# Latents loop: a third buffer for the centred latents, and another order of the raises of the score tops

## Chip, cores, metric

One core of one Trainium2 chip. The metric is the device time of one execution, in microseconds. Before the change it is 3732.46 us, the median of three runs (3731.1 to 3738.72).

## What is computed

Four layers of cross attention and feed-forward networks over x [32, 56, 128] with a context of [32, 1500, 128]. The change touches the attention of the fourth layer (L3). There the residual stream gives the latents (56 queries per batch, 8 heads of 64), and keys and values come from the normalised context and the latents together, 1556 keys in all:

```python
def _L3_xattn_ref(x, latents, mask, ...):   # x: context, latents: layer-normed stream
    x = layer_norm(x, ln_x_w, ln_x_b)
    latents = layer_norm(latents, ln_l_w, ln_l_b)
    q = latents @ Wq
    kv = jnp.concatenate([x, latents], axis=1) @ Wkv
    k, v = jnp.split(kv, 2, axis=-1)
    q, k, v = map(to_heads, (q, k, v))
    q = l2norm(q) * q_scale
    k = l2norm(k) * k_scale
    sim = jnp.einsum('bhid,bhjd->bhij', q, k) * SCALE
    sim = jnp.where(full_mask, sim, max_neg)
    attn = jax.nn.softmax(sim, axis=-1)
    out = jnp.einsum('bhij,bhjd->bhid', attn, v)
    out = out.transpose(0, 2, 1, 3).reshape(b, m, INNER)
    return layer_norm(out @ Wo, ln_o_w, ln_o_b)
```

## The kernel before

The program is one core's instruction streams, written engine by engine (TensorE is `pe`, VectorE `dve`, ScalarE `act`, GpSimd `pool`), each engine working through its own list in order and waiting for counts of semaphores (`wait_ge`). `attention_latents` holds the loop over the 32 batches (B), from about 2440 to 3620 us of the span.

A batch's 1500 context keys are 12 tiles (KT) of 125 keys (KP) on partitions; a 13th tile holds its 56 latents as keys (T = 13). All scores of a tile are [125 keys, 448], for 8 heads x 56 queries. `SCORED` is the order of the scores: the latents' tile first (score 0), then tiles 0 to 11 (scores 1 to 12). So score i is tile i - 1.

The loop is a software pipeline. While batch b is weighed, batch b + 1 gets its keys' norms and its scores, and the context of batch b + 2 is turned:

- PE, in one pass for b: 13 `key_product`s of b + 1 (L2206 to L2208, three matmuls each), with `turn_maxima(b)` (L2236, four transposes of the joined top) behind the second of them and `spread_maxima(b)` behind the fifth; four `weigh`s of b (L2260); 13 `score_product`s of b + 1 (L2227 to L2229) into two PSUM banks in turn, with more `weigh`s among them, and behind scores 7, 8 and 9 a third of the transposes of context b + 2 (L2186), behind score 10 `turn_latents(b + 2)` (L2192); at last `weigh_latents(b)` (L2269), which reads `lat_N`, the latents of b with keys on partitions. A `score_product` i waits until scale i - 2 has freed its bank.
- DVE: `mix`, `maxima(b)` on the turned top, 13 `reduce_squares` (L2427), `invert_norms`, then for each score i of b + 1 `scale_scores` (L2453, for the latents' tile L2455), which reads PSUM and writes S. Among them the running maximum over keys, `top` [125, 2, 448]: `raise_top` (L2466) takes two tiles at a time, 896 columns, behind scores 5, 7, 9 and 11 and once more behind the last; `raise_by_latents` (L2471) behind score 8; `join_tops` (L2475) then joins the two halves. `center_latents(b + 2)` (L2492) stands ahead of the last scale; it writes `lat_N`, and with two buffers waits until `weigh_latents(b)` has read the one that it overwrites. `key_product(b + 2, 1)` waits for it, since it shares PSUM bank 1.
- ACT: squares of the keys (L2363), `take_shift` (L2382), 13 exponentials (L2386), then `normalize(b + 2)` (L2342, writes z) and `take_context` (L2354 writes xn, L2357 writes `xn_hi`).
- POOL: 13 additions of the shift to S (L2150), copies of queries, and three `split_context` (L2141): `xn_lo` = xn - `xn_hi`, 500 columns each, which wait for L2357.

`topped` counts the raises of a batch, NTOP of them; `turn_maxima` waits for all.

Of the kernel before, what the change touches and what calls it, by code (L numbers as in the profile page):

```python
# [16 lines left out]
ALU = mybir.AluOpType  # L17
# [3 lines left out]
B, SQ, D = 32, 56, 128  # L21
SK = 1500
KT = 12
# [17 lines left out]
HQ3 = H8 * SQ  # L41
# [1801 lines left out]
def attention_latents(nc, s, a):  # L1843
# [5 lines left out]
    with ExitStack() as ctx:  # L1849
        def sb(name, shape, dt=F32):  # L1850
            return ctx.enter_context(nc.sbuf_tensor(f"l3_{name}", shape, dt))
# [11 lines left out]
        bx_rows = sb("bx_rows", [SQ, D])  # L1863
# [208 lines left out]
        T = KT + 1  # L2072
# [4 lines left out]
        def space(name, shape, dt=F32):  # L2077
            return loop_space.enter_context(nc.sbuf_tensor(f"l3_{name}", shape, dt))
# [2 lines left out]
        xn_full = s.xn  # L2081
        xn_hi = [space(f"xn_hi{u}", [D, SK], F32R) for u in range(2)]
        xn_lo = [space(f"xn_lo{u}", [D, SK], F32R) for u in range(2)]
        lat_N = [space(f"lat_N{u}", [SQ, D]) for u in range(2)]
        squares = s.ctx_stats[:, :, :, :].rearrange("p b t k -> p (b t k)")[:, 0:4 * HID].rearrange("p (n c) -> p n c", n=4)
        norms = space("norms", [KP, T, H8])
        inv_norms = space("inv_norms", [KP, T, H8])
# [2 lines left out]
        S = [space(f"S{u}", [KP, T, HQ3]) for u in range(2)]  # L2090
        top = space("top", [KP, 2, HQ3])
# [12 lines left out]
                "raw_made", "S_made", "topped", "top_turned", "maxed", "diag_made", "spread_made", "shift_made",  # L2104
                "shifted", "exps_made", "weighed", "lat_weighed", "sums_made", "lat_mixed", "mixed_made", "inv_sums",
                "heads_made", "heads_taken", "y_made", "y_taken"))
        NTOP = KT // 2 + 1
        RAISED = {2: 0, 4: 1, 6: 3, 8: 4, 10: 5}
        SCORED = [KT] + list(range(KT))

        def rows(t):
# [63 lines left out]
        def _(pe):  # L2175
# [55 lines left out]
            def turn_maxima(b):  # L2231
                pe.wait_ge(topped, b * NTOP + NTOP)
                if b >= 2:
                    pe.wait_ge(y_taken, b - 1)
                for j in range(NP):
                    mm = nc.tensor.transpose(s.ps[0:2 * SQ, 4, j * KP:(j + 1) * KP], top[:, 0, j * 2 * SQ:(j + 1) * 2 * SQ],  # L2236
                                             s.ident[0:KP, 0:KP])
                mm.then_inc(top_turned, 1)
# [26 lines left out]
            def weigh_latents(b):  # L2265
                pe.wait_ge(exps_made, b * T + T)
                if b:
                    pe.wait_ge(heads_taken, b)
                nc.tensor.matmul(s.ps[:, 7, 0:HQ3], lat_N[b % 2][:, :], S[b % 2][0:SQ, KT, :], start=True, stop=True)\  # L2269
                    .then_inc(lat_weighed, 1)  # L2270

            def sums(b):
# [27 lines left out]
            for b in range(-1, B):  # L2300
# [28 lines left out]
                if b >= 0:  # L2329
                    weigh_latents(b)  # L2330
# [90 lines left out]
        def _(dve):  # L2421
            def reduce_squares(b, t):
                if t == 0 and b:
                    dve.wait_ge(root_made, b)
                r = rows(t)
                dve.wait_ge(squared, b * T + t + 1)
                nc.vector.tensor_reduce(norms[0:r, t, :], squares[0:r, (b * T + t) % 4, :].rearrange("p (h d) -> p h d", h=H8),  # L2427
                                        AX.X, ALU.add).then_inc(reduced, 1)

            def invert_norms(b):  # L2430
                dve.wait_ge(root_made, b + 1)
                nc.vector.tensor_scalar(inv_norms[:, :, :], inv_norms[:, :, :], L2_EPS, None, ALU.max).then_inc(inv_made, 1)
                dve.wait_ge(inv_made, b * 2 + 1)
                nc.vector.reciprocal(inv_norms[:, :, :], inv_norms[:, :, :]).then_inc(inv_made, 1)
                dve.wait_ge(inv_made, b * 2 + 2)

            def take_queries_lo(b):
                dve.wait_ge(G_taken, b + 1)
                nc.vector.tensor_tensor(G_lo[:, :], s.ps[:, 4, 0:HQ3], G_hi[:, :].bitcast(F32), ALU.subtract)\
                    .then_inc(G_lo_made, 1)  # L2440
# [17 lines left out]
            def raise_top(b, t):  # L2458

                dve.wait_ge(S_made, b * T + t + 3)  # L2460
                if t == 2 and b:
                    dve.wait_ge(top_turned, b)
                elif t > 2:
                    dve.wait_ge(topped, b * NTOP + RAISED[t])
                pair = S[b % 2][:, t:t + 2, :]
                nc.vector.tensor_tensor(top[:, :, :], S[b % 2][:, 0:2, :] if t == 2 else top[:, :, :], pair, ALU.max)\  # L2466
                    .then_inc(topped, 1)

            def raise_by_latents(b):
                dve.wait_ge(topped, b * NTOP + 2)  # L2470
                nc.vector.tensor_tensor(top[0:SQ, 1, :], top[0:SQ, 1, :], S[b % 2][0:SQ, KT, :], ALU.max).then_inc(topped, 1)  # L2471

            def join_tops(b):
                dve.wait_ge(topped, b * NTOP + NTOP - 1)
                nc.vector.tensor_tensor(top[:, 0, :], top[:, 0, :], top[:, 1, :], ALU.max).then_inc(topped, 1)  # L2475

            def maxima(b):
                dve.wait_ge(top_turned, b + 1)
                nc.vector.tensor_reduce(neg_max[:, :], s.ps[0:2 * SQ, 4, 0:NP * KP].rearrange("p (j k) -> p j k", j=NP),
                                        AX.X, ALU.max, negate=True).then_inc(maxed, 1)  # L2480
                dve.wait_ge(maxed, b + 1)
                if b:
                    dve.wait_ge(spread_made, b)
                nc.vector.tensor_tensor(diag[:, :, :], bcast(s.ident[0:2 * SQ, 0:2 * SQ], NP, 1),
                                        bcast(neg_max[:, :], 2 * SQ, 2), ALU.mult).then_inc(diag_made, 1)

            def center_latents(b):

                dve.wait_ge(lat_turned, b + 1)
                if b >= 2:  # L2490
                    dve.wait_ge(lat_weighed, b - 1)
                nc.vector.tensor_tensor(lat_N[b % 2][:, :], s.ps[0:SQ, 1, 0:D], bx_rows[:, :], ALU.subtract)\  # L2492
                    .then_inc(lat_made, 1)

            def mix(b):

                dve.wait_ge(weighed, b + 1)
                if b:
                    dve.wait_ge(heads_made, b)
                nc.vector.tensor_copy(mixed[:, :], s.ps[:, 6, 0:HQ3]).then_inc(mixed_made, 1)  # L2500

            def invert_sums(b):
                dve.wait_ge(sums_made, b + 1)
                if b:
                    dve.wait_ge(heads_taken, b)
                nc.vector.reciprocal(inv[:, :], s.ps[:, 7, 0:NP * SQ]).then_inc(inv_sums, 1)

            def take_heads(b):
                dve.wait_ge(inv_sums, b + 1)
                dve.wait_ge(heads_made, b + 1)  # L2510
                if b:
                    dve.wait_ge(y_made, b)
                nc.vector.tensor_tensor(heads[:, :, :].rearrange("p j q -> p (j q)"), s.ps[:, 7, NP * SQ:2 * NP * SQ],
                                        inv[:, :], ALU.mult).then_inc(heads_taken, 1)

            def take_output(b):
                dve.wait_ge(y_made, b + 1)
                nc.vector.tensor_scalar(latents[:, b * SQ:(b + 1) * SQ], s.ps[:, 4, 0:SQ], out_bias[:, 0:1], None, ALU.add)\
                    .then_inc(y_taken, 1)
# [4 lines left out]
            for b in range(-1, B):  # L2524
                if b >= 1:
                    mix(b - 1)
                if b >= 0:
                    maxima(b)
                for t in range(T):
                    if b + 1 < B:  # L2530
                        reduce_squares(b + 1, t)
                    if t == 6 and b >= 1:
                        invert_sums(b - 1)
                    if t == 8 and b + 1 < B:
                        take_queries_lo(b + 1)
                    if t == 11 and b >= 1:
                        take_heads(b - 1)
                if b + 1 < B:
                    invert_norms(b + 1)
                    for i in range(T):  # L2540
                        if i == KT and b + 2 < B:
                            center_latents(b + 2)
                        scale_scores(b + 1, i)
                        if i == 1 and b >= 1:
                            take_output(b - 1)
                        if i >= 5 and i % 2 == 1:
                            raise_top(b + 1, i - 3)
                        if i == 8:
                            raise_by_latents(b + 1)
                    raise_top(b + 1, KT - 2)  # L2550
                    join_tops(b + 1)
                elif b >= 1:
                    take_output(b - 1)
            mix(B - 1)
# [119 lines left out]
```

## Time and profile before

| | us |
|---|---|
| median of three runs | 3732.46 |
| span of the profiled execution, first to last instruction | 3750.7 |
| PE busy in it | 3321.1 |
| DVE busy in it | 2533.2 |
| ACT busy in it | 2094.4 |
| POOL busy in it | 1151.3 |

The profile comes from one execution, whose span is 18.2 us above the median of the timed runs. It lists for each engine what it ran, from when, how long, and how long the engine had idled before, with the instruction that ended the wait (the releaser). Matmuls are pipelined: their starts overlap the ends of those before.

### The profile page before, as it was taken

The numbers are of one execution on the slowest core, as the hardware profiler recorded it, in microseconds if no ns is written. First come the engines' busy times: TensorE is split into PE (matmuls) and PEld (weight loads), VectorE is DVE, ScalarE is ACT, GpSimd is POOL, SyncE is SP. The second block draws the span as 40 slices with busy tenths as digits, with TensorE's granted clock in tenths as the row PEclk, the third lists the DMA queues.
The fourth block names the chain that finished last, engine by engine and source line by source line (L and its number), as shares of the span: only waits on it lengthen the run. The fifth ranks groups of instructions, "written<-read, shape, count | busy, mean of one in ns | idle before, by whom it ended". The sixth has DMA issues, their size and how long they took to land. (4 is left out here: it accounts for less than half of the span.)

```text
span 3750.7 us, 96944 instructions
## 1 busy us (share of the span) xinstructions
PE 3321.1 (89%) x40742; PEld 2446.1 (65%) x40742; DVE 2533.2 (68%) x3627; ACT 2094.4 (56%) x3894; POOL 1151.3 (31%) x1140
## 2 busy tenths in 40 slices
PE   7876999999998569999999994689999999999989
PEld 5664777777777556777777762456666666666655
DVE  5844677777764347777777746577878787878751
ACT  4511566665654124666665644467776767676733
POOL 0034221221220442221221200155454545555530
PEclk9977999999999788999999996799999999999989
DMA  7735556655652335545545510100000000000000
GB/s 200 207 93 160 155 155 165 167 150 159 172 142 45 97 109 137 134 121 125 138 118 123 138 33 0 32 25 17 25 17 25 17 26 23 20 25 17 17 17 10
DMA packets 134105, 333.74 MB, mean 89 GB/s; under 512 B 56259, under 2 KB 78347, under 8 KB 133675
## 3 DMA queue, kind: packets, MB, share of 16 engines
q1 hardware_dynamic: 130539, 321.11, 32.5%
q8 instruction: 323, 5.29, 0.6%
q0 software_dynamic: 3136, 6.46, 0.5%
q14 instruction: 107, 0.88, 0.1%
HBM read 162.39 MB, written 17.17 MB: 48 GB/s over the span
## 5 line engine op out<-in xcount | busy, mean ns | idle before, releaser
L2150 POOL TENSOR_TENSOR l_S<-l_S,l_shift 125x448 f32<-125x448 f32 (+1 forms) x416 | 461.4, 1147 | 329.2 <-ACT l_shift L2382 326.7
L1466 ACT ACTIVATE L1a_probs<-ps 125x448 f32<-125x448 f32 x768 | 383.7, 544 | 203.5 <-PE ps L1366 190.1
L1466 ACT ACTIVATE L2a_probs<-ps 125x448 f32<-125x448 f32 x768 | 383.1, 544 | 203.8 <-PE ps L1366 190.5
L1499 DVE TENSOR_REDUCE L2a_chunk_max<-ps 112x1 f32<-112x1000 f32 x256 | 301.1, 1196 | 150.3 <-PE ps L1325 149.9
L1499 DVE TENSOR_REDUCE L1a_chunk_max<-ps 112x1 f32<-112x1000 f32 x256 | 300.9, 1196 | 136.6 <-PE ps L1325 136.1
L2363 ACT ACTIVATE ctx_stats<-ps 125x512 f32<-125x512 f32 (+1 forms) x416 | 248.3, 597 | 180.0 <-PE ps L2208 170.8
L2260 PE MATMUL ps<-l_S,l_z 125*128 125x448 f32 x768 | 344.1, 545 | 0.0
L2427 DVE TENSOR_REDUCE l_norms<-ctx_stats 125x8 f32<-125x512 f32 (+1 forms) x416 | 268.3, 676 | 77.7 <-ACT ctx_stats L2363 77.7
L2453 DVE SCALAR_TENSOR_TENSOR l_S<-ps,l_neg_cols,l_inv_norms 125x448 f32<-125x448 f32 x384 | 256.3, 680 | 81.4 <-PE ps L2229 76.8
L1325 PE MATMUL ps<-L1a_keys,L1a_queries 98*112 98x500 f32 x768 | 264.8, 427 | 46.8 <-DVE L1a_chunk_max L1499 20.7
L1325 PE MATMUL ps<-L2a_keys,L2a_queries 96*112 96x500 f32 x768 | 264.4, 427 | 47.0 <-DVE L2a_chunk_max L1499 20.3
L1270 POOL TENSOR_TENSOR L1a_k_lo<-L1a_k_full,L1a_k_hi 128x1000 fp32r<-128x1000 f32 x64 | 115.0, 1797 | 612.2 <-ACT L1a_k_hi L1423 609.7
L1366 PE MATMUL ps<-L2a_queries,L2a_keys 98*125 98x224 f32 x1536 | 296.2, 295 | 6.2 <-DMA L2a_queries<-L2a_max_lo 5.7
L1366 PE MATMUL ps<-L1a_queries,L1a_keys 100*125 100x224 f32 x1536 | 296.1, 295 | 5.7 <-DMA L1a_queries<-L1a_max_lo 5.1
L1270 POOL TENSOR_TENSOR L2a_k_lo<-L2a_k_full,L2a_k_hi 128x1000 fp32r<-128x1000 f32 x64 | 114.8, 1794 | 602.2 <-ACT L2a_k_hi L1423 599.7
L1366 PEld LDWEIGHTS ps<-L2a_queries,L2a_keys 98*125 98x125 f32 x1536 | 244.1, 189 | 67.3 <-issue 13.5
L1366 PEld LDWEIGHTS ps<-L1a_queries,L1a_keys 100*125 100x125 f32 x1536 | 244.3, 189 | 66.4 <-issue 13.5
L2386 ACT ACTIVATE l_S<-l_S 125x448 f32<-125x448 f32 (+1 forms) x416 | 222.4, 571 | 8.5 <-POOL l_S L2150 8.1
L2141 POOL TENSOR_TENSOR l_xn_lo<-xn,l_xn_hi 128x500 fp32r<-128x500 f32 x96 | 143.8, 1510 | 243.8 <-ACT l_xn_hi L2357 243.7
L2227 PE MATMUL ps<-l_G_hi,l_xn_hi 128*125 128x448 f32 x384 | 206.3, 537 | 8.0 <-DVE l_S L2455 5.4
L2206 PE MATMUL ps<-l_wk_hi,l_xn_hi 128*125 128x512 f32 x384 | 180.3, 470 | 5.5 <-ACT ctx_stats L2363 1.2
L1382 PE MATMUL ps<-L1a_probs,L1a_v 125*9 125x56 f32 x12288 | 176.9, 214 | 1.5 <-issue 1.5
(494 smaller groups left out, 7100.9 us busy)
## 6 DMA issues: line engine op xcount, KB each, us to landing
L1a_keys<-L1a_k_hi SPq DMA_DIRECT2D x256, 187.5 KB
L2a_keys<-L2a_k_hi SPq DMA_DIRECT2D x256, 187.5 KB
L1a_ctx_T<-in_ctx_T SPq DMA_DIRECT2D x32, 750.0 KB, 6.2
xn<-L_valid SPq DMA_DIRECT2D x32, 750.0 KB, 7.7
L1a_keys<-L1a_k_lo SPq DMA_DIRECT2D x128, 187.5 KB
L2a_ctx_T<-in_ctx_T SPq DMA_DIRECT2D x32, 750.0 KB, 6.4
L2a_keys<-L2a_k_lo SPq DMA_DIRECT2D x128, 187.5 KB
a_ctx_N<-in_ctx_N SPq DMA_DIRECT2D x32, 672.0 KB
```

Of the source, the lines that this page charges most:

```text
L1270: nc.gpsimd.tensor_tensor(k_lo[:, cols], k_full[:, cols], k_hi[:, cols].bitcast(F32), ALU.subtract)\
L1325: mm = nc.tensor.matmul(s.ps[0:RW, bank(item) + half, 0:KC], queries[b % NQ][0:SHIFT, r // 2, r % 2 * RW:(r % 2 + 1) * RW], keys[b % NKB][ ...
L1366: mm = nc.tensor.matmul(s.ps[0:KP, i % 3, g % 2 * GC4:(g % 2 + 1) * GC4], keys[b % NKB][:, g, t * KP:(t + 1) * KP], queries[b % NQ][:, g, ...
L1466: nc.scalar.activation(probs[t % NPR][:, h * HQ // 2:(h + 1) * HQ // 2], s.ps[0:KP, i % 3, 0:HQ // 2], ACT.Exp).then_inc(probs_made, 1)
L1499: ins = nc.vector.tensor_reduce(chunk_max[:, n, 0:1], product, AX.XY, ALU.max)
L2150: nc.gpsimd.tensor_tensor(S[b % 2][0:r, t, :], S[b % 2][0:r, t, :], shift[0:r, :], ALU.add)\
L2227: nc.tensor.matmul(out, tile_of(b, t, 0), G_hi[:, :], start=True, stop=False)
L2260: mm = nc.tensor.matmul(s.ps[:, 6, 0:HQ3], z[b % 3][:, t, 1:D + 1], S[b % 2][:, t, :], start=(t == 0), stop=(t == KT - 1))
L2363: nc.scalar.activation(squares[0:rows(t), (b * T + t) % 4, :], s.ps[0:rows(t), t % 2, 0:HID], ACT.Square)\
L2386: nc.scalar.activation(S[b % 2][0:rows(t), t, :], S[b % 2][0:rows(t), t, :], ACT.Exp).then_inc(exps_made, 1)
L2427: nc.vector.tensor_reduce(norms[0:r, t, :], squares[0:r, (b * T + t) % 4, :].rearrange("p (h d) -> p h d", h=H8), AX.X, ALU.add).then_inc( ...
L2453: ins = nc.vector.scalar_tensor_tensor(*heads_of, neg_cols[:, b, t:t + 1], factors, ALU.add, ALU.mult)
```

## The change

`lat_N` gets three buffers in place of two, and `center_latents(b)` waits for the latents' product of batch b - 3 and not b - 2. `raise_top` stands behind scores 4, 6, 8 and 10, right behind the scale of its own second tile, and takes tiles 2 and 3 (together with 0 and 1), 4 and 5, 6 and 7, 8 and 9. `raise_by_latents` stands behind score 7. `join_tops` stands behind score 11 and no longer at the end. Tiles 10 and 11 are taken one by one into the joined half by a new function, `raise_by_tile`, behind scores 11 and 12. NTOP grows from 7 to 8.

```diff
--- before.py
+++ after.py
@@ -2081,7 +2081,7 @@
         xn_full = s.xn
         xn_hi = [space(f"xn_hi{u}", [D, SK], F32R) for u in range(2)]
         xn_lo = [space(f"xn_lo{u}", [D, SK], F32R) for u in range(2)]
-        lat_N = [space(f"lat_N{u}", [SQ, D]) for u in range(2)]
+        lat_N = [space(f"lat_N{n}", [SQ, D]) for n in range(3)]
         squares = s.ctx_stats[:, :, :, :].rearrange("p b t k -> p (b t k)")[:, 0:4 * HID].rearrange("p (n c) -> p n c", n=4)
         norms = space("norms", [KP, T, H8])
         inv_norms = space("inv_norms", [KP, T, H8])
@@ -2104,8 +2104,8 @@
                 "raw_made", "S_made", "topped", "top_turned", "maxed", "diag_made", "spread_made", "shift_made",
                 "shifted", "exps_made", "weighed", "lat_weighed", "sums_made", "lat_mixed", "mixed_made", "inv_sums",
                 "heads_made", "heads_taken", "y_made", "y_taken"))
-        NTOP = KT // 2 + 1
-        RAISED = {2: 0, 4: 1, 6: 3, 8: 4, 10: 5}
+        NTOP = KT // 2 + 2
+        RAISED = {2: 0, 4: 1, 6: 3, 8: 4}
         SCORED = [KT] + list(range(KT))
 
         def rows(t):
@@ -2266,7 +2266,7 @@
                 pe.wait_ge(exps_made, b * T + T)
                 if b:
                     pe.wait_ge(heads_taken, b)
-                nc.tensor.matmul(s.ps[:, 7, 0:HQ3], lat_N[b % 2][:, :], S[b % 2][0:SQ, KT, :], start=True, stop=True)\
+                nc.tensor.matmul(s.ps[:, 7, 0:HQ3], lat_N[b % 3][:, :], S[b % 2][0:SQ, KT, :], start=True, stop=True)\
                     .then_inc(lat_weighed, 1)
 
             def sums(b):
@@ -2471,8 +2471,13 @@
                 nc.vector.tensor_tensor(top[0:SQ, 1, :], top[0:SQ, 1, :], S[b % 2][0:SQ, KT, :], ALU.max).then_inc(topped, 1)
 
             def join_tops(b):
-                dve.wait_ge(topped, b * NTOP + NTOP - 1)
+                dve.wait_ge(topped, b * NTOP + 5)
                 nc.vector.tensor_tensor(top[:, 0, :], top[:, 0, :], top[:, 1, :], ALU.max).then_inc(topped, 1)
+
+            def raise_by_tile(b, t):
+                dve.wait_ge(S_made, b * T + t + 2)
+                dve.wait_ge(topped, b * NTOP + t - 4)
+                nc.vector.tensor_tensor(top[:, 0, :], top[:, 0, :], S[b % 2][:, t, :], ALU.max).then_inc(topped, 1)
 
             def maxima(b):
                 dve.wait_ge(top_turned, b + 1)
@@ -2487,9 +2492,9 @@
             def center_latents(b):
 
                 dve.wait_ge(lat_turned, b + 1)
-                if b >= 2:
-                    dve.wait_ge(lat_weighed, b - 1)
-                nc.vector.tensor_tensor(lat_N[b % 2][:, :], s.ps[0:SQ, 1, 0:D], bx_rows[:, :], ALU.subtract)\
+                if b >= 3:
+                    dve.wait_ge(lat_weighed, b - 2)
+                nc.vector.tensor_tensor(lat_N[b % 3][:, :], s.ps[0:SQ, 1, 0:D], bx_rows[:, :], ALU.subtract)\
                     .then_inc(lat_made, 1)
 
             def mix(b):
@@ -2543,12 +2548,14 @@
                         scale_scores(b + 1, i)
                         if i == 1 and b >= 1:
                             take_output(b - 1)
-                        if i >= 5 and i % 2 == 1:
-                            raise_top(b + 1, i - 3)
-                        if i == 8:
+                        if i in (4, 6, 8, 10):
+                            raise_top(b + 1, i - 2)
+                        if i == 7:
                             raise_by_latents(b + 1)
-                    raise_top(b + 1, KT - 2)
-                    join_tops(b + 1)
+                        if i == KT - 1:
+                            join_tops(b + 1)
+                        if i >= KT - 1:
+                            raise_by_tile(b + 1, i - 1)
                 elif b >= 1:
                     take_output(b - 1)
             mix(B - 1)
```

## Rows read from the trace of the kernel before

**Rows 1.** The page: busy us, share and instructions of each engine.

```profile
PE 3321.1 (89%) x40742; PEld 2446.1 (65%) x40742; DVE 2533.2 (68%) x3627; ACT 2094.4 (56%) x3894; POOL 1151.3 (31%) x1140
```

**Rows 2.** Table by stretches: length, busy us of each engine, granted clock, DMA.

```profile
1400.00:1600.00 200.00, 181.71 (x3252) 137.82 (x3252) 140.78 (x144) 108.16 (x202) 45.60 (x48) 0.93 0.55 134
...
2500.00:3550.00 1050.00, 994.74 (x5106) 670.96 (x5104) 840.51 (x1222) 762.77 (x1424) 564.06 (x519) 1.00 0.08 21
```

**Rows 3.** Waits of PE (us, times, longest): whole span, then 2500 to 3550.

```profile
PE ps L2236 <- DVE l_top L2475: 39.9, 32, 1.4
...
PE ps L2186 <- ACT l_z L2342: 24.8, 30, 6.3
...
PE ps L2236 <- DVE l_top L2475: 34.6, 28, 1.2
```

**Rows 4.** Timeline of PE: start us, us, instruction, idle time before and releaser.

```profile
3000.18 0.65 PE L2186 MATMUL ps<-ident,l_z 125*128 125x125 f32 x4 [0.64 <-ACT l_z L2342]
...
3007.79 1.02 PE L2269 MATMUL ps<-l_S,l_lat_N 56*128 56x448 f32 x2
...
3010.00 0.39 PE L2208 MATMUL ps<-l_wk_hi,l_xn_lo 128*125 128x512 f32 x1
3011.63 0.64 PE L2236 MATMUL ps<-ident,l_top 125*112 125x125 f32 x4 [1.23 <-DVE l_top L2475]
```

**Rows 5.** Timeline of DVE, the last scores of the same iteration.

```profile
3001.48 0.68 DVE L2453 SCALAR_TENSOR_TENSOR l_S<-ps,l_neg_cols,l_inv_norms 125x448 f32<-125x448 f32 x1
...
3003.87 1.08 DVE L2466 TENSOR_TENSOR l_top<-l_top,l_S 125x896 f32<-125x896 f32 x1
3005.06 1.40 DVE L2453 SCALAR_TENSOR_TENSOR l_S<-ps,l_neg_cols,l_inv_norms 125x448 f32<-125x448 f32 x2
3006.39 1.84 DVE L2466 TENSOR_TENSOR l_top<-l_top,l_S 125x896 f32<-125x896 f32 x1
3008.91 0.28 DVE L2492 TENSOR_TENSOR l_lat_N<-ps,l_bx_rows 56x128 f32<-56x128 f32 x1 [0.68 <-PE ps L2269]
3009.12 0.67 DVE L2453 SCALAR_TENSOR_TENSOR l_S<-ps,l_neg_cols,l_inv_norms 125x448 f32<-125x448 f32 x1
3009.82 1.09 DVE L2466 TENSOR_TENSOR l_top<-l_top,l_S 125x896 f32<-125x896 f32 x1
3010.95 0.63 DVE L2475 TENSOR_TENSOR l_top<-l_top 125x448 f32<-125x448 f32 x1
```

**Rows 6.** Timeline of POOL in the same iteration, and one row of ACT.

```profile
3002.48 1.32 POOL L2141 TENSOR_TENSOR l_xn_lo<-xn,l_xn_hi 128x500 fp32r<-128x500 f32 x1 [6.72 <-ACT l_xn_hi L2357]
...
3004.16 1.91 POOL L2141 TENSOR_TENSOR l_xn_lo<-xn,l_xn_hi 128x500 fp32r<-128x500 f32 x1 [0.35 <-ACT l_xn_hi L2357]
...
3006.03 1.25 POOL L2141 TENSOR_TENSOR l_xn_lo<-xn,l_xn_hi 128x500 fp32r<-128x500 f32 x1
...
3005.25 0.62 ACT L2357 ACTIVATE l_xn_hi<-xn 128x500 fp32r<-128x500 f32 x1
```

**Rows 7.** Timelines of DVE and PE, scores 4 to 7 of the next iteration.

```profile
3033.19 0.68 DVE L2453 SCALAR_TENSOR_TENSOR l_S<-ps,l_neg_cols,l_inv_norms 125x448 f32<-125x448 f32 x1 [0.69 <-PE ps L2229]
3034.56 0.68 DVE L2453 SCALAR_TENSOR_TENSOR l_S<-ps,l_neg_cols,l_inv_norms 125x448 f32<-125x448 f32 x1 [0.69 <-PE ps L2229]
3035.16 1.08 DVE L2466 TENSOR_TENSOR l_top<-l_S 125x896 f32<-125x896 f32 x1
...
3035.38 0.72 PE L2227 MATMUL ps<-l_G_hi,l_xn_hi 128*125 128x448 f32 x1
...
3037.14 0.65 PE L2186 MATMUL ps<-ident,l_z 125*128 125x125 f32 x4 [0.64 <-ACT l_z L2342]
```

**Rows 8.** Timelines of DVE and POOL in the scores of batch 0.

```profile
2447.94 1.53 DVE L2466 TENSOR_TENSOR l_top<-l_top,l_S 125x896 f32<-125x896 f32 x1
...
2447.14 1.39 POOL L2141 TENSOR_TENSOR l_xn_lo<-xn,l_xn_hi 128x500 fp32r<-128x500 f32 x1 [0.19 <-ACT l_xn_hi L2357]
...
2448.49 2.09 POOL L2141 TENSOR_TENSOR l_xn_lo<-xn,l_xn_hi 128x500 fp32r<-128x500 f32 x1
```

## The prediction

> **What bounds the kernel now.** I began with the page's busy shares: TensorE (PE) is busy for 89% of the span, VectorE (DVE) for 68% [rows 1]. The change touches only the loop over the 32 batches of the latents' attention, so I then took the table by stretches: from 2500 to 3550 us PE is busy for 994.7 of 1050 us, that is 94.7%, with a granted clock of 1.00, and DVE for 80% [rows 2]. So the loop is paced by PE, and only what removes an idle gap of PE can shorten it. The waits of PE name two [rows 3]: the transposes of the joined top (L2236, in `turn_maxima`) wait for DVE's last `l_top` (L2475, `join_tops`) 39.9 us over the 32 batches, and the transposes of the next context (L2186) wait for ScalarE's `l_z` 24.8 us, 6.3 of them once ahead of the loop. In the steady part the first wait is 34.6/28 = 1.236 us a batch.
>
> One iteration read in order of time shows where the 1.23 us come from. On PE [rows 4] the last latents' product (L2269) ends at 3007.79 + 1.02 = 3008.81, two key products follow and end at 3010.39, and the top's transposes start only at 3011.63. On DVE [rows 5] `center_latents` (L2492) starts at 3008.91, after 0.68 us of idling until that L2269; behind it, in DVE's order, stand the last scale (L2453, 3009.12), the last pair raise (L2466, 3009.82) and the join (L2475, 3010.95 to 3011.58). The score that this last scale takes has been lying in PSUM since PE's product before L2269, so the order, not the data, holds it back. The iteration after is the same, 36.96 us later (the first L2186 of each starts at 3000.18 and 3037.14) [rows 4, 7], and the 28 waits on L2236 are alike: the longest prints as 1.2, the mean is 1.236 [rows 3].
>
> **What the change takes out and puts in, on DVE.** Per batch it removes the pair raise of tiles 10 and 11 (1.09 us) and adds two raises of one tile each. Such an operation has the join's shape, 0.63 us; so DVE has 2 x 0.63 - 1.09 = 0.17 us more work. Everything else is moved. A dependent operation starts 0.04 us after the end of the one before (3009.12 + 0.67 = 3009.79, then 3009.82), an independent one some 0.08 us before that end [rows 5]; so each raise that now stands right behind its own scale costs about 0.12 us more of DVE time. No instruction of another engine is added, no DMA is moved, and SP's and POOL's queues are as before. The one wait that changes, in `center_latents`, now asks for the latents' product of one batch earlier, which ended a whole iteration ago: it costs nothing, and the 0.68 us of idling [rows 5] go. What is late next is then the DVE chain itself.
>
> **The early scores.** In the iteration shown, the raise of tiles 2 and 3 now starts behind scale 4, at 3033.19 + 0.68 + 0.04 = 3033.91, and ends at 3034.99. Scale 5 so starts at 3034.91 and not at 3034.56, and ends at 3035.59 [rows 7]. Score 7 needs the bank that scale 5 frees: its product, which starts at 3035.38 today, comes up to 0.35 us later. That would cost 0.35 us a batch, but right behind it PE idles 0.64 us until 3037.14 for ScalarE's `l_z` [rows 7], a chain that hangs on the top's transposes through shift, exponentials and normalisation and not on the scores. I let it absorb the 0.35 us: cost nothing; its price uncovered is a rival below. Scale 6 ends at 3036.19, the next raise at 3037.31, scale 7 at 3037.91, the latents' raise at 3038.44: just in time for scale 8, which starts at 3038.43 today.
>
> **The end of the scores, where POOL comes in.** Back in the first iteration. The pair raise that starts at 3006.39 takes 1.84 us, while the one at 3003.87 takes 1.08 [rows 5]. POOL shows why: its split of the context (L2141), two SBUF inputs like the raise, runs from 3006.03 to 3007.28, and the raise ends 0.95 us after it, that is as if it had started 0.13 us before POOL's end. The other way round, the split at 3004.16 falls into the raise that ends at 3004.95, takes 1.91 us in place of 1.25 and ends 1.12 us after the raise [rows 5, 6]. The two exclude each other, and where both wait, the one that asked first gets in: at 2447.94 a raise waits for a split, and the split issued after it, at 2448.49, takes 2.09 us since the raise goes ahead [rows 8]. The scales (one input from PSUM) keep their 0.68 us beside POOL. With that, step by step:
>
> - Scale 8 ends at 3002.16; the raise of tiles 6 and 7 runs 3002.20 to 3003.28 and holds the first split (issued at 3002.48) until 3003.28 + 1.12 = 3004.40. The second follows, to 3005.61.
> - Scale 10 ends at 3005.06 + 0.68 = 3005.74; the raise of tiles 8 and 9 runs 3005.78 to 3006.86. The third split needs ScalarE's `l_xn_hi` (3005.25 + 0.62 = 3005.87) and would start near 3005.95 [rows 6]: the raise is ahead by 0.17 us, and the split ends at 3006.86 + 1.12 = 3007.98.
> - Scale 11: 3006.78 to 3007.46. The join would start at 3007.38, but waits for the split: end 3007.98 - 0.13 + 0.62 = 3008.47.
> - Tile 10 raised: 3008.51 to 3009.13. `center_latents`: 3009.05 to 3009.33, 0.13 us later than today, so that the second key product gives way by some 0.1 us at most, ahead of the top anyway. Scale 12 (tile 11): 3009.26 to 3009.93. Tile 11 raised: 3009.97 to 3010.59.
>
> The top is ready at 3010.59 in place of 3011.58: 0.99 us earlier, and of PE's 1.24 us gap 0.25 are left. What comes after (maximum, diagonal, shift, POOL's additions, exponentials) hangs on the transposes and moves with them.
>
> **The sum.** 39.9 us over 32 turns, less 1.4 us each for the first and the last, leave 30 turns with 37.1 us [rows 3]. 30 x 0.99 = 29.7 us. In the first and the last turn DVE works without pause through the scores (no weighing beside them, or no context to turn), so the 0.17 us and the added dependences eat about what the shorter end gives: I take 0, from -0.5 to +0.5 us each. The profiled span is 18.2 us above the median of the three runs; the waits are DVE's and PE's own, so I take the same microseconds off the median: 3732.5 - 29.7 = 3702.8, forecast **3703 us**.
>
> **A rule weighed.** The Trainium skill, page SBUF — State Buffer, section Who interferes with whom, says that a VectorE instruction with two SBUF inputs contends with a GpSimd one that reads SBUF, and that whichever is first keeps the interface for its whole length. That rule speaks against the change, which puts one more such operation (three in place of two) after score 10. By the rule the gain is the 0.99 us above; the 1.84 and 2.09 us of the rows agree with it.
>
> **Rivals.** (a) No hold at the join: POOL's split is over in time, or the hold is shorter than I take. The join ends at 3008.00, tile 11 is raised at 3010.12, before PE arrives at 3010.39: the whole gap goes, 37.1 us, 3695 us. For it: PE's next need is only 0.2 us ahead. Against it: rows 5, 6 and 8, all held. (b) Score 7's 0.35 us are not absorbed, because the wait for `l_z` moves with PE's own work: 30 x (0.99 - 0.35) = 19.2 us, 3713 us. For it: ScalarE runs key squares and normalisation in one queue that PE feeds. Against: 0.64 us of idling stand there today. (c) The third split gets ahead of the raise of tiles 8 and 9, 0.17 us being little. The raise then ends at about 3008.15, the join at 3009.29, tile 11 is raised at 3011.41: 0.17 us saved a batch, 5 us, 3727 us. For it: one late `raw_made`. Against: the distance repeats with the 36.96 us period. Against: in 2500 to 3550 us the clock stays at 1.00 with gaps of 1.24 and 0.64 us, and nothing adds work. The change not doing what it says would need the new wait of `center_latents` to block still; a product ended 36 us earlier can't.
>
> **How the numbers follow.** Forecast 0.53, (a) 0.15, (b) 0.17, (c) 0.09, (d) 0.06. Within 0.2% (7.5 us, about what a measurement of this kernel can tell from no change) lies (c) alone; so faster 0.85, same 0.09, slower 0.06. The range takes in the forecast, (a) and (b), with 1 us for the two end turns and 2 us for the scatter of a median: 3693 to 3716.
>
> **What would show it.** In the changed kernel PE's wait on the top's transposes should be near 30 x 0.25 = 7 us plus the two end turns, released by the single-tile raise; `center_latents` should have no idle time before it; the join should take about 1.1 us in place of 0.63 and POOL's third split about 2.0 us; the `l_z` wait should fall from 0.64 to near 0.3 us, with score 7's product later; the period should be 35.97 us. A join of 0.63 us means (a); an unchanged `l_z` wait with a shifted score 7 means (b); a raise of tiles 8 and 9 of over 2 us means (c); a granted clock under 1.00 in the loop means (d). I am wrong if something that I hold tied to the top's transposes is not: then the gap reappears at L2186 or at a score.

## The result, and the profile after

Measured side by side the changed kernel takes 0.9916 of the time of before, with an interval of 0.9901 to 0.993: 3709.72 us (median of four runs) against 3735.59 us. 0.84% of 3735.59 us is 31 us (26 to 37 by the interval), the difference of the medians 26 us. (The quotient of the two medians is 0.9931, at the end of that interval.) Forecast were 29.7 us and 3703 us, in a range of 3693 to 3716 us. Of the 6.7 us between 3703 and 3709.72, 3.1 us are the reference: 3735.59 us here, 3732.46 us when the forecast was made.

The spans of the two profiled executions differ by 41 us, more than the loop can account for: from the first to the last transposes of the top it takes 1146.1 us before (2454.29 to 3600.36) and 1118.7 us after (2445.17 to 3563.84), 27.4 us less. The rest lies outside; 9.1 us of it stand ahead of the first transposes. What stands there is nearly the same code in all kernels of this study, and yet the first transposes come anywhere from 2438 to 2455 us. So below I compare periods: the distance from one batch's first transposes (L2236) to the next batch's, as the median over the steady batches of a profile. It repeats to some hundredths of a microsecond.

The waits of PE, 2500 to 3550 us; columns as in [rows 3]. First the one that [rows 3] lacks, of the kernel before:

```profile
PE ps L2186 <- ACT l_z L2342: 18.0, 28, 0.7
```

and those of the changed kernel:

```profile
PE ps L2186 <- ACT l_z L2342: 16.8, 28, 0.6
PE ps L2236 <- DVE l_top L2480: 8.1, 28, 0.3
PE ps L2227 <- DVE l_S L2455: 1.7, 1, 1.7
```

The wait on the top's transposes went from 34.6 us to 8.1 us, or from 1.236 to 0.29 us a batch, and what ends it is now the raise of a single tile (L2480). The wait for `l_z` is 0.60 us a batch in place of 0.64.
```profile
2500.00:3550.00 1050.00, 1020.49 (x5209) 682.52 (x5208) 861.07 (x1282) 780.43 (x1458) 593.64 (x526) 1.00 0.08 21
```

The end of one batch's scores on DVE, the counterpart of [rows 5]. The transposes start at 3169.70 here:

```profile
3161.19 1.09 DVE L2466 TENSOR_TENSOR l_top<-l_top,l_S 125x896 f32<-125x896 f32 x1
...
3164.79 1.09 DVE L2466 TENSOR_TENSOR l_top<-l_top,l_S 125x896 f32<-125x896 f32 x1
3165.80 0.68 DVE L2453 SCALAR_TENSOR_TENSOR l_S<-ps,l_neg_cols,l_inv_norms 125x448 f32<-125x448 f32 x1
3166.39 1.07 DVE L2475 TENSOR_TENSOR l_top<-l_top 125x448 f32<-125x448 f32 x1
3167.57 0.63 DVE L2480 TENSOR_TENSOR l_top<-l_top,l_S 125x448 f32<-125x448 f32 x1
3168.11 0.28 DVE L2497 TENSOR_TENSOR l_lat_N<-ps,l_bx_rows 56x128 f32<-56x128 f32 x1
3168.31 0.67 DVE L2453 SCALAR_TENSOR_TENSOR l_S<-ps,l_neg_cols,l_inv_norms 125x448 f32<-125x448 f32 x1
3169.01 0.63 DVE L2480 TENSOR_TENSOR l_top<-l_top,l_S 125x448 f32<-125x448 f32 x1
```

and POOL's three splits beside it, the counterpart of [rows 6]:

```profile
3161.47 3.14 POOL L2141 TENSOR_TENSOR l_xn_lo<-xn,l_xn_hi 128x500 fp32r<-128x500 f32 x2 [6.73 <-ACT l_xn_hi L2357]
3164.95 2.03 POOL L2141 TENSOR_TENSOR l_xn_lo<-xn,l_xn_hi 128x500 fp32r<-128x500 f32 x1 [0.34 <-ACT l_xn_hi L2357]
```

The reader should see three things. `center_latents` (L2497) has no idle time before it. The join (L2475) takes 1.07 us where it took 0.63 [rows 5]. And the third split takes 2.03 us where it took 1.25 [rows 6]: the raise that starts at 3164.79 is ahead of it by 0.16 us and holds it until 3165.88, the split ends at 3166.98, and the join, which ends 0.48 us later at 3167.46, waited for it.

The period is 36.02 us against 36.97, so 0.95 us less; forecast was 35.97. One batch of the profile took 37.25 us: a single operation of DVE that takes 0.78 us elsewhere took 3.03, and PE waited 1.7 us for what follows it (the third row of the waits). Such an outlier appears in eight of the eleven profiles, that of the kernel before among them, once in some 30 batches; x5, which contains the whole change, has none. So it is no part of the change.

```profile
2968.33 3.03 DVE L2432 TENSOR_SCALAR l_inv_norms<-l_inv_norms 125x104 f32<-125x104 f32 x1 [1.39 <-ACT l_inv_norms L2376]
```

### The profile page after: what moved, and what is told of

Its sections match the earlier page's. It is cut to its first block and busy times, and to the rows that moved or that the text cites. A ratio compares the mean times of both kernels' runs of the same rounds, so it can differ in the third digit from the quotient of the medians.

```text
span 3709.4 us, 97007 instructions
## 1 busy us (share of the span) xinstructions
PE 3315.6 (89%) x40742; PEld 2436.6 (66%) x40742; DVE 2528.3 (68%) x3659; ACT 2094.5 (56%) x3894; POOL 1170.7 (32%) x1140
## 5 line engine op out<-in xcount | busy, mean ns | idle before, releaser
L2260 PE MATMUL ps<-l_S,l_z 125*128 125x448 f32 x768 | 343.6, 544 | 0.0
L2141 POOL TENSOR_TENSOR l_xn_lo<-xn,l_xn_hi 128x500 fp32r<-128x500 f32 x96 | 163.4, 1714 | 243.7 <-ACT l_xn_hi L2357 243.6
L2227 PE MATMUL ps<-l_G_hi,l_xn_hi 128*125 128x448 f32 x384 | 198.4, 517 | 6.9 <-DVE l_S L2455 4.0
```

The lines of the kernel that those rows point to most:

```text
L2227: nc.tensor.matmul(out, tile_of(b, t, 0), G_hi[:, :], start=True, stop=False)
L2260: mm = nc.tensor.matmul(s.ps[:, 6, 0:HQ3], z[b % 3][:, t, 1:D + 1], S[b % 2][:, t, :], start=(t == 0), stop=(t == KT - 1))
```

## The experiments

Theory A is the walk of the prediction: the period follows the time at which the top is ready, along DVE's chain and with the mutual holds of DVE and POOL. The first four kernels take the two halves of the change apart. "Top's gap" is PE's idle time ahead of the top's transposes.

The timed ratios follow the periods only to some 0.2% of the whole time, 8 us: x6 has a period 0.02 us shorter than before and a ratio of 1.0021. What makes up that rest stays open. The intervals of x2, x3 and x4 all overlap that of the change (0.9901 to 0.993), so it is the periods that rank these kernels, each from one profile, whose batches agree to some hundredths of a microsecond.

**x1, the buffer alone**: the kernel before with this edit.

```diff
-        lat_N = [space(f"lat_N{u}", [SQ, D]) for u in range(2)]
+        lat_N = [space(f"lat_N{n}", [SQ, D]) for n in range(3)]
...
-                nc.tensor.matmul(s.ps[:, 7, 0:HQ3], lat_N[b % 2][:, :], S[b % 2][0:SQ, KT, :], start=True, stop=True)\
+                nc.tensor.matmul(s.ps[:, 7, 0:HQ3], lat_N[b % 3][:, :], S[b % 2][0:SQ, KT, :], start=True, stop=True)\
...
-                if b >= 2:
-                    dve.wait_ge(lat_weighed, b - 1)
-                nc.vector.tensor_tensor(lat_N[b % 2][:, :], s.ps[0:SQ, 1, 0:D], bx_rows[:, :], ALU.subtract)\
+                if b >= 3:
+                    dve.wait_ge(lat_weighed, b - 2)
+                nc.vector.tensor_tensor(lat_N[b % 3][:, :], s.ps[0:SQ, 1, 0:D], bx_rows[:, :], ALU.subtract)\
```

> The kernel before with the third latents' buffer alone, raises as before. Theory A (the walk of the prediction: the top's chain on VectorE, with the two engines' holds): centring starts behind the held raise at 3008.15, the last scale ends at 3009.03, pair raise and join at 3010.82 in place of 3011.58, so 0.76 us a batch, period 36.21 us, some 23 us less than before; TensorE's wait on the top's transposes 0.47 us. Theory B (the wait for the latents' product was all that held the top): the period comes out as in the changed kernel, 36.02 us. Theory C (the order of the raises does it all): nothing, 36.97 us.

Period 36.18 us, top's gap 0.46 us; ratio to before 0.9947 (0.993 to 0.9964). Theory A's 36.21 and 0.47 us hold. The pair raise of tiles 8 and 9 is still held (1.84 us), centring follows it at once:

```profile
3165.07 1.84 DVE L2466 TENSOR_TENSOR l_top<-l_top,l_S 125x896 f32<-125x896 f32 x1
3166.84 0.27 DVE L2492 TENSOR_TENSOR l_lat_N<-ps,l_bx_rows 56x128 f32<-56x128 f32 x1
3167.04 0.66 DVE L2453 SCALAR_TENSOR_TENSOR l_S<-ps,l_neg_cols,l_inv_norms 125x448 f32<-125x448 f32 x1
3167.74 1.09 DVE L2466 TENSOR_TENSOR l_top<-l_top,l_S 125x896 f32<-125x896 f32 x1
3168.86 0.63 DVE L2475 TENSOR_TENSOR l_top<-l_top 125x448 f32<-125x448 f32 x1
```

**x2, the order alone**: the changed kernel with the edit of x1 taken back.

> The changed kernel with two latents' buffers, so that centring waits again for the latents' product of two batches back. Theory A: with the join held by GpSimd's third split, centring comes up at -1.58 us ahead of the top's transposes, 0.29 us behind the end of that product (-1.87), so the wait is over by then: period 36.02 us as in the changed kernel, the third buffer is worth nothing in it. Theory B (the buffer does it): the gap of 1.23 us is back, period 36.97 us.

Period 36.01 us, top's gap 0.285 us; ratio 0.9933 (0.9911 to 0.9955). The third buffer adds nothing to the order: the join is held so long that the latents' product is over when centring comes up. PE first, then DVE of x2:

```profile
3164.19 1.02 PE L2269 MATMUL ps<-l_S,l_lat_N 56*128 56x448 f32 x2
```

```profile
3163.78 1.08 DVE L2475 TENSOR_TENSOR l_top<-l_top 125x448 f32<-125x448 f32 x1
3164.96 0.63 DVE L2480 TENSOR_TENSOR l_top<-l_top,l_S 125x448 f32<-125x448 f32 x1
3165.51 0.28 DVE L2497 TENSOR_TENSOR l_lat_N<-ps,l_bx_rows 56x128 f32<-56x128 f32 x1
```

The product ends at 3165.21, centring starts at 3165.51 without idling, 0.30 us later.

**x3, tiles 10 and 11 as a pair and the join at the end**: the changed kernel with this edit (and with NTOP, `RAISED` and the count that `join_tops` waits for set to match).

```diff
-                        if i == KT - 1:
-                            join_tops(b + 1)
-                        if i >= KT - 1:
-                            raise_by_tile(b + 1, i - 1)
+                    raise_top(b + 1, KT - 2)
+                    join_tops(b + 1)
```

> The changed kernel (three buffers, raises behind scores 4, 6, 8, 10, latents behind 7), but tiles 10 and 11 as one pair and the join at the end, as before the change. Theory A: no operation of VectorE with two SBUF inputs runs while GpSimd's third split does (3006.86 to 3007.98); centring 3007.38, last scale ends at 3008.27, pair raise 3009.39, join 3010.06, before TensorE arrives at 3010.39: the gap goes to 0, period 35.73 us, 8.5 us less than the changed kernel. Theory B (single raises and the early join are what shortens the tail; the hold costs little): top ready later than in the changed kernel by the pair raise and join less one single raise, 1.09 + 0.63 - 0.63 = 1.1 us, period 36.3 to 37.0 us.

Period 35.52 us; 3700.4 us, ratio 0.9896 (0.9874 to 0.9918). The raise of tiles 8 and 9 is ahead of the third split and ends at 3160.63; from there to the split's end at 3161.75 no operation of DVE with two SBUF inputs comes up. The join takes 0.63 us and ends at 3163.80, before the transposes start at 3164.01. POOL first, then DVE:

```profile
3159.71 2.04 POOL L2141 TENSOR_TENSOR l_xn_lo<-xn,l_xn_hi 128x500 fp32r<-128x500 f32 x1 [0.34 <-ACT l_xn_hi L2357]
```

```profile
3159.54 1.09 DVE L2466 TENSOR_TENSOR l_top<-l_top,l_S 125x896 f32<-125x896 f32 x1
...
3162.04 1.09 DVE L2466 TENSOR_TENSOR l_top<-l_top,l_S 125x896 f32<-125x896 f32 x1
3163.17 0.63 DVE L2475 TENSOR_TENSOR l_top<-l_top 125x448 f32<-125x448 f32 x1
```

The direction was theory A's, the size was not: 0.50 us less than the changed kernel, not 0.29. The reason stands in PE's rows. In x3:

```profile
3163.77 0.40 PE L2208 MATMUL ps<-l_wk_hi,l_xn_lo 128*125 128x512 f32 x1
3164.01 0.59 PE L2236 MATMUL ps<-ident,l_top 125*112 125x125 f32 x4
3164.36 0.47 PE L2206 MATMUL ps<-l_wk_hi,l_xn_hi 128*125 128x512 f32 x1
```

and in the changed kernel:

```profile
3169.00 0.39 PE L2208 MATMUL ps<-l_wk_hi,l_xn_lo 128*125 128x512 f32 x1
3169.70 0.64 PE L2236 MATMUL ps<-ident,l_top 125*112 125x125 f32 x4 [0.31 <-DVE l_top L2480]
3170.09 0.47 PE L2206 MATMUL ps<-l_wk_hi,l_xn_hi 128*125 128x512 f32 x1
```

Unhindered, the transposes start 0.24 us after the start of the matmul before, whose row lasts 0.40; with the wait they start 0.70 us after it, and the next work 0.39 in place of 0.35 us later. The wait costs 0.46 + 0.04 = 0.50 us, where the row says 0.31: the last 0.16 us of the matmul before, which the transposes overlap when nothing holds them (0.40 - 0.24), count as busy.

**x6, x3 with two buffers.**

> The same with two latents' buffers. Theory A: centring waits for the latents' product again, the last scale starts at 3009.12 as in the kernel before and pair raise and join follow: gap 1.23 us, period 36.97 us, as before the change, though all raises but the last stand earlier. So here the third buffer is worth the whole 1.24 us, where in the changed kernel it is worth nothing. Theory B (early raises alone help): period under 36.5 us.

Period 36.95 us, gap 1.235 us, ratio 1.0021 (1.0009 to 1.0033). So in this order the buffer is worth 36.95 - 35.52 = 1.43 us a batch, in the order of the change nothing. (The idle row of 1.235 us and 0.2 us that the row leaves out, called refilling below, make up that 1.43.)

The next four test the hold, the slope and what comes after the top.

**x4, the third split held back until the top is complete**: the changed kernel, edited in `split_context(b, g)`.

```diff
                 pool.wait_ge(xn_hi_made, b * NG + g + 1)
+                if g == NG - 1 and b >= 2:
+                    pool.wait_ge(topped, b * NTOP)
```

> The changed kernel, with GpSimd's third split of each context held back until the top of the batch being scored is complete; nothing else moves. Theory A (the split holds the join): the join takes 0.63 us, the last single raise ends at 3010.12, ahead of TensorE; no wait on the top's transposes is left, and the period is that of x3, 35.52 us, since with a gap goes also some 0.2 us that TensorE needs to fill again. Theory B (the join is late for another reason): period 36.02 us as in the changed kernel.

Period 35.56 us, no wait on the top is left; ratio 0.9905 (0.9888 to 0.9922). The join is short again once the split is elsewhere (lines are two further down in this kernel); DVE, then POOL:

```profile
3168.14 0.61 DVE L2477 TENSOR_TENSOR l_top<-l_top 125x448 f32<-125x448 f32 x1
```

```profile
3171.07 1.26 POOL L2143 TENSOR_TENSOR l_xn_lo<-xn,l_xn_hi 128x500 fp32r<-128x500 f32 x1 [4.71 <-DVE l_top L2482]
```

**x5, one raise more**: the changed kernel, with the raise of tile 11 done twice.

```diff
-        NTOP = KT // 2 + 2
+        NTOP = KT // 2 + 3
...
+            def raise_again(b):
+                dve.wait_ge(topped, b * NTOP + 8)
+                nc.vector.tensor_tensor(top[:, 0, :], top[:, 0, :], S[b % 2][:, KT - 1, :], ALU.max).then_inc(topped, 1)
...
+                        if i == KT:
+                            raise_again(b + 1)
```

> The changed kernel with the raise of tile 11 done twice (the second changes nothing), one dependent 0.63 us operation more between the last scale and the transposes. Theory A (the top's chain sets the period, with nothing behind it to absorb): 0.66 us more a batch, gap 0.95 us, period 36.68 us, some 20 us more than the changed kernel. Theory D (another chain of the loop, that of the next context's z, is about as late and shares the load): less than 0.4 us more.

Period 36.67 us, gap 0.95 us; ratio 0.999 (0.9977 to 1.0003). 0.64 of the 0.66 us added come out at the end: from the top's chain to the period the slope is one. One more operation of 0.63 us at this place costs two thirds of what the change gives.

**x8, the context turned one score later**, on x3.

```diff
-                    if b + 2 < B and 7 <= i < 7 + NG:
-                        turn_context(b + 2, i - 7)
-                    elif b + 2 < B and i == 7 + NG:
+                    if b + 2 < B and 8 <= i < 8 + NG:
+                        turn_context(b + 2, i - 8)
+                    elif b + 2 < B and i == 8 + NG:
```

> x7 without the hold on the third split. The split then comes some 1.4 us later than in x3 and falls on the last pair raise. Theory A (the two exclude each other): the raise is held for 0.7 us, the join ends at about 3010.8, a wait of 0.3 to 0.4 us on the top's transposes is back, period 35.2 to 35.3 us, 0.5 us above x7. Theory B (no hold that matters at the tail): period 34.7 us as x7.

**x7, the same with the third split held back as in x4.**

> x3 with the next context turned one score later (behind scores 8, 9 and 10, the latents behind 11) and the third split held back as in x4. The wait for ScalarE's z hangs on the top's transposes, 25.5 us behind them in both kernels. Theory A: turning 1.4 us later covers the 0.58 us wait, and 0.2 us of refilling go with it: no wait of TensorE over 0.1 us is left, period 34.7 us, some 23 us less than x3. Theory D (z moves with TensorE's work): the wait stays near 0.6 us, period 35.5 us. Slower than x3 if the latents, turned late, keep key product 1 waiting.

x7 has a period of 34.68 us and takes 3671.1 us, ratio 0.9809 (0.9795 to 0.9823): 1.9% less than before, and the shortest period of this study. The wait for `l_z` of 0.6 us a batch is gone, as theory A had it. From 2500 to 3450 us its only wait of PE over the threshold of the view is of the kind of the outlier told of above:

```profile
PE ps L2229 <- DVE l_S L2457: 1.7, 1, 1.7
```

x8 has 34.91 us, ratio 0.9817 (0.9802 to 0.9832); by the timed runs alone the two cannot be told apart. Its last pair raise is held as forecast, until 0.96 us after the end of the third split at 3144.77, but the price is 0.22 us, not 0.5. POOL, then DVE:

```profile
3141.54 3.23 POOL L2141 TENSOR_TENSOR l_xn_lo<-xn,l_xn_hi 128x500 fp32r<-128x500 f32 x2 [0.39 <-ACT l_xn_hi L2357]
```

```profile
3143.89 1.84 DVE L2466 TENSOR_TENSOR l_top<-l_top,l_S 125x896 f32<-125x896 f32 x1
3145.76 0.63 DVE L2475 TENSOR_TENSOR l_top<-l_top 125x448 f32<-125x448 f32 x1
```

I had taken 3010.8 for the end of the join, set against the last matmul ahead of the transposes, which starts at 3010.00 there [rows 4]; here it starts at 3146.02 and the join ends 0.37 us later, at 3146.39, so some 0.4 us sooner than I took it. PE's row has a gap of 0.02 us, and yet the transposes start 0.43 us after the start of the matmul before (0.23 in x7): a wait that the list of waits leaves out costs 0.2 us.

```profile
3146.02 0.40 PE L2208 MATMUL ps<-l_wk_hi,l_xn_lo 128*125 128x512 f32 x1
3146.45 0.64 PE L2236 MATMUL ps<-ident,l_top 125*112 125x125 f32 x4
```

**x9, the first pair raise back behind score 5**, in the changed kernel.

```diff
-                        if i in (4, 6, 8, 10):
+                        if i == 5:
+                            raise_top(b + 1, 2)
+                        if i in (6, 8, 10):
                             raise_top(b + 1, i - 2)
```

> The changed kernel with the first pair raise behind score 5 again, as before the change, the others as changed. It undoes the 0.35 us by which scale 5 came later. Theory A (TensorE still had weighing to stream when score 7 was due, so that delay was covered whoever waits for z): score 7 follows score 6 by 1.36 us as in the kernel before (1.40 in the changed one), the wait for z stays at 0.6 us, period 36.0 us. Theory D (the delay was real and the wait for z took it up): the wait for z grows by some 0.3 us to 0.9 us, period still 36.0 us.

The wait for z is 0.64 us (18.5 us in 29), so it did not take up the delay: theory A on that point. The last matmul of score 7 starts 1.36 us behind that of score 6, in the changed kernel 1.40. But both theories missed the period, which is 36.15 us. In x9 the later raises run late, and that of tiles 6 and 7 comes up after the first split and not before it:

```profile
3166.23 1.92 DVE L2466 TENSOR_TENSOR l_top<-l_top,l_S 125x896 f32<-125x896 f32 x1
```

```profile
3165.94 1.26 POOL L2141 TENSOR_TENSOR l_xn_lo<-xn,l_xn_hi 128x500 fp32r<-128x500 f32 x1 [6.72 <-ACT l_xn_hi L2357]
```

It is held until the split is over, scale 9 comes late, and PE waits for its bank at score 11:

```profile
3168.79 0.47 PE L2227 MATMUL ps<-l_G_hi,l_xn_hi 128*125 128x448 f32 x1 [0.20 <-DVE l_S L2453]
```

0.29 us decide there who goes first, which in the change falls the other way. With PE late already at score 11, the top's transposes hardly wait any more: they start 0.34 us after the start of the matmul before, where the changed kernel has 0.70. The 0.36 us saved there are less than what the late scores cost, and the period is 0.12 us longer. x9 has one timed run (3717.74 us) and no interval; I rest on its period alone.

## Why the prediction was right, and where not

- **What bounds the loop**: right. PE's wait on the top was the place; x5 adds 0.66 us to the chain and gets 0.64.
- **The end of the scores**: right, each step to within 0.07 us. Forecast against the trace, in us before the transposes (forecast for 3010.64): scale 12 starts 1.38 and 1.39, centring 1.59 and 1.59, the join ends 2.17 and 2.24. The gap left is 0.29 us in place of 0.25, the join 1.07 us in place of 1.1, the third split 2.03 in place of 2.0. x4 shows that the split is what holds the join: with the split moved and nothing else, it takes 0.61 us.
- **The wait of `center_latents`**: right that it goes and costs nothing. What I did not draw from my own walk is that the order alone removes it: centring at 3009.05 stands behind the product's end at 3008.81. x2 shows it. The third buffer is unused room in this version.
- **The early scores**: the step that failed. Score 7 was to come 0.35 us later and the wait for `l_z` to shrink to near 0.3 us; it stayed at 0.60. The last matmul of score 7 starts 0.04 us later than it did (1.40 us behind that of score 6 in place of 1.36, by the median), though scale 5 ends 0.36 us later against score 6, since PE had two weighing matmuls (L2260) to stream when the bank was due. Scores 6 and 7 on PE, before the change and then after it:

```profile
3034.77 0.37 PE L2229 MATMUL ps<-l_G_hi,l_xn_lo 128*125 128x448 f32 x1
3034.97 0.92 PE L2260 MATMUL ps<-l_S,l_z 125*128 125x448 f32 x2
...
3036.14 0.36 PE L2229 MATMUL ps<-l_G_hi,l_xn_lo 128*125 128x448 f32 x1
```

```profile
3156.82 0.37 PE L2229 MATMUL ps<-l_G_hi,l_xn_lo 128*125 128x448 f32 x1
3157.03 0.92 PE L2260 MATMUL ps<-l_S,l_z 125*128 125x448 f32 x2
3157.70 0.47 PE L2227 MATMUL ps<-l_G_hi,l_xn_hi 128*125 128x448 f32 x1
...
3158.22 0.37 PE L2229 MATMUL ps<-l_G_hi,l_xn_lo 128*125 128x448 f32 x1
```

I had read the start of a matmul's row as the moment at which PE needs its data; before the change, the row at 3035.38 [rows 7] lasts 0.72 us because it overlaps that work. It changed nothing in the sum: I had set the cost at nothing, and nothing it was, but the cover I named was not the one that worked. That term came out right by luck. Rival (b) never came to a test, as there was no 0.35 us for `l_z` to absorb.
- **The ScalarE chain hangs on the top's transposes**: right. L2186 follows the transposes by 25.51 us after the change (3169.70 to the row below) and by 25.51 before (3011.63 to 3037.14 [rows 4, 7]); in x5, with the transposes 0.66 us later in the chain, it is 25.49 us (median). PE's row, of the changed kernel:

```profile
3195.21 0.43 PE L2186 MATMUL ps<-ident,l_z 125*128 125x125 f32 x2 [0.64 <-ACT l_z L2342]
```

- **The sum**: 30 x 0.95 = 28.5 us by the periods for 29.7 forecast; the loop of the two profiles, with the outlier of 1.2 us in the changed one, differs by 27.4. Mis-sized was the whole gap: I put 1.24 us on it where x3 and x6 measure 1.43 to 1.45. The change keeps a rest of the wait and with it these 0.2 us, so that the error did not show in the forecast, which is luck too; rival (a) would have come out 0.2 us a batch better than its 37.1 us.
- **Rivals**: (a) is what x3 and x4 build. (c) did not occur: the raise was ahead by 0.16 us (0.16 or 0.17 in 27 of 28 batches), forecast 0.17; x9 shows that the mechanism is real at another place. (d) did not occur: the clock is 1.00 in x7 too, where PE is busy for 946 of 950 us.

```profile
2500.00:3450.00 950.00, 945.97 (x4888) 646.01 (x4887) 791.48 (x1176) 729.26 (x1371) 537.18 (x491) 1.00 0.09 24
```

## What to carry to other kernels

When an engine that must finish a chain shares an exclusive resource with another one, walk the chain with the other engine's timeline beside it: here the order "pair and join at the end" beats "join early, then singles" by 0.50 us a batch, because the early join falls on the third split; with the split moved (x4) 0.04 us are left between them. Take the two halves of a change apart before keeping both; the buffer was dead weight here, and became worth 1.4 us a batch in another order. And once one wait is gone, go for the next in the list: turning the context one score later, with the split out of the way, gave nearly as much again (x3 to x7: 0.84 us a batch) as the change.

## What the hardware showed that I had not expected

- A wait of PE costs more than its idle row: 0.50 us for a row of 0.31, 0.22 us for a gap of 0.02 us (x8 against x7), 1.43 us for one of 1.235 (x6 against x3). Starts of matmuls have to be compared, not gaps.
- The holds between DVE and POOL are regular to a hundredth: a pair raise that comes up during a split ends 0.95 us after it in the kernel before [rows 5, 6] and 0.95 us in x9 (3168.15 and 3167.20), and 0.16 us of lead decide the order in batch after batch. The Trainium skill (SBUF — State Buffer, Who interferes with whom) has the rule that the first one keeps the shared interface for its whole instruction. These traces agree: a raise of 1.08 us ends 0.95 us after the split, and a split of 1.25 us ends 1.12 us after the raise [rows 5, 6], so hardly anything of the one that waits is done beside the other.
- With PE busy for 99.6% of 950 us the granted clock stayed at 1.00.
